# Windowed attention in one score pass: 32-query blocks in five groups, four quads of heads in four row groups, and 128-row tiles around it

### What does this kernel compute?

```python
# x: (8, 512, 128); 16 heads of 8; window: a query sees itself and the 128 keys before it
def spectral(x, theta, phi, theta_noise, phi_noise):
    real = einsum('bti,io->bto', x, cos(theta + theta_noise))
    imag = einsum('bti,io->bto', x, sin(phi + phi_noise))
    return sqrt(real * real + imag * imag)
def attention(x, wq, wk, wv, wo):
    q, k, v = (heads(x @ w) for w in (wq, wk, wv)); q, k = rope(q), rope(k)
    mask = (j <= i) & (i - j <= 128)
    probs = softmax(where(mask, einsum('bqhd,bkhd->bhqk', q, k) * 8 ** -0.5, min))
    return einsum('bhqk,bkhd->bqhd', probs, v).reshape(b, s, -1) @ wo
def block(x):
    h = x + attention(layernorm(x) * g1 + b1, wq, wk, wv, wo)
    n = layernorm(h) * g2 + b2
    return h + (silu(n @ w1) * (n @ w3)) @ w2          # hidden size 352
x = x + 0.5 * spectral(layernorm(x), ...)
x = x + block(layernorm(x))
x = x + 0.5 * spectral(layernorm(x), ...)
```

### What was edited?

Nearly the whole program is rewritten. The rows are worked in tiles of 128 (three units of one, one and two tiles in the front, single tiles behind the attention). The attention takes blocks of 32 queries, with a window of 160 keys each, in five groups of four or three blocks. The partitions of a score bank are four heads times 32 queries, and each of the four quads of heads has its own bank and its own 32 rows of TensorE. The scores are made once: mask, scores, negated maximum (VectorE), the maximum added into the same bank by a matmul, exp (ScalarE), a transpose of 32x32 blocks by VectorE into `prob_T`, and a multiplication with block-diagonal values. `q_heads` and `v_heads` are made by ScalarE with a mask per head. The high and low parts, the selectors, `k_stack` and GpSimd's masking are gone. The swapped projection weights come from the host, and the packed load `qkv_sb` grows from 389 to 716 columns. Each engine's program is a written list of calls.

```diff
-HALVES = 2
-HALF = SEQ // HALVES
-PHASES = HALVES * QUADS
-KEY_BLOCKS = (((0, 0, 2, 0), (1, 1, 1, 2 * P)), ((1, 2, 1, 0), (2, 2, 2, P), (3, 3, 1, 3 * P)))
+TILES = SEQ // P
+BQ = 32
+NJ = SEQ // BQ
+WIN = P + BQ
+VC = 4 * (HD + 1)
+UNITS = ((0, 1), (1, 2), (2, 4))
+GROUPS = ((0, 1, 2, 3), (4, 5, 6), (7, 8, 9), (10, 11, 12), (13, 14, 15))
+COMPLETE = (2, 6, 8, 10)
...
-        k_stack = sb("k_stack", [P, QUADS, 4, SEQ], FP32R)
-        q_stack = sb("q_stack", [P, PHASES, HALF], FP32R)
-        q_shifted = sb("q_shifted", [P, PHASES, HALF], FP32R)
-        v_ones = sb("v_ones", [P, SEQ // P, HEADS, ROWS])
+        rope = sb("rope", [P, 2, SEQ])
+        q_heads = sb("q_heads", [P, NJ, 4, BQ])
+        v_heads = sb("v_heads", [P, NJ, QUADS, VC])
+        nmax = sb("nmax", [P, NG, QUADS, 4], FP32R)
+        prob = sb("prob", [P, QUADS, 4 * P])
+        prob_T = sb("prob_T", [P, QUADS, (NJ + 1) * WIN])
...
...
+            def split_heads(k, c):
+                act.wait_ge(*((roped_dve[0], 1) if k == 0 else (roped_pool[0], k)))
+                lo, hi = UNITS[k]
+                src = rope[:, 0, cols(k)].rearrange("p (j n) -> p j n", n=BQ)
+                activation(q_heads[:, TJ * lo:TJ * hi, c, :], src, ACT.Copy, scale=qmask[:, c:c + 1]).then_inc(heads_act, 1)
...
+            def exp(g, i):
+                act.wait_ge(shifted, QUADS * g + i + 1)
+                if g > 0:
+                    act.wait_ge(turned, QUADS * (g - 1) + i + 1)
+                blocks, cs = layout(g)
+                n = len(blocks) * cs
+                activation(prob[:, i, 0:n], SCORE_BANK[i][:, 0:n], ACT.Exp).then_inc(exp_done, 1)
...
+            def maximum(g, i):
+                dve.wait_ge(scores, QUADS * g + i + 1)
+                blocks, cs = layout(g)
+                n = len(blocks)
+                v.tensor_reduce(nmax[:, g, i, 0:n], SCORE_BANK[i][:, 0:n * cs].rearrange(
+                    "p (j c) -> p j c", c=cs), AX, ALU.max, negate=True).then_inc(max_done, 1)
+
+            def turn(g, i):
+                blocks, cs = layout(g)
+                n = len(blocks)
+                dve.wait_ge(exp_done, QUADS * g + i + 1)
+                j0 = blocks[0]
+                dst = prob_T[:, i, j0 * WIN:(j0 + n) * WIN].rearrange("p (j c) -> p j c", c=WIN)[:, :, WIN - cs:WIN]
+                src = prob[:, i, 0:n * cs].rearrange("p (j c) -> p j c", c=cs)
+                v.transpose(dst, src).then_inc(turned, 1)
...
+            def mask(g, i):
...
+                if g > 0:
+                    pe.wait_ge(exp_done, QUADS * (g - 1) + i + 1)
...
+            def score(g):
...
+                for m, j in enumerate(blocks):
+                    low = max(BQ * j - P, 0)
+                    keys = BQ * (j + 1) - low
+                    for i in range(QUADS):
+                        part = slice(BQ * i, BQ * (i + 1))
+                        ins = mm(SCORE_BANK[i][:, (m + 1) * cs - keys:(m + 1) * cs], q_heads[part, j].rearrange("p c n -> p (c n)"),
+                                 rope[part, 1, low:low + keys], start=False, stop=True, skip_group_check=True)
+                        if m == n - 1:
+                            ins.then_inc(scores, 1)
+
+            def shift(g, i):
...
+                pe.wait_ge(max_done, QUADS * g + i + 1)
+                mm(SCORE_BANK[i][:, 0:n * cs].rearrange("p (j c) -> p j c", c=cs), ident_r[:, :],
+                   nmax[:, g, i, 0:n].unsqueeze(2).to_broadcast([P, n, cs]), start=False, stop=True,
+                   skip_group_check=True).then_inc(shifted, 1)
+
+            def weigh(u):
+                g, a = divmod(u, 2)
...
+                pe.wait_ge(turned, 2 * (u + 1))
...
+                for j in range(first, blocks[-1] + 1):
+                    low, high = max(j, blocks[0]), min(j + 4, blocks[-1]) + 1
+                    col = low * WIN + (j - low + 4) * BQ
+                    to = 2 * P * a + BQ * (SLOT[g] + low - blocks[0])
+                    for b in range(2):
+                        dst = OUT_BANK[2 * BQ * b:2 * BQ * b + VC, to:to + BQ * (high - low)]
+                        ins = mm(dst, v_heads[:, j, 2 * a + b, :], turned_blocks(2 * a + b, col, high - low), start=(j == first),
+                                 stop=True, skip_group_check=True)
                 ins.then_inc(pv_done, 1)
...
-            for slot in range(4 * PHASES):
...
+            score(3)
+            normed2T(0)
+            weigh(4)
+            hidden(0)
+            shift(3, 0)
+            shift(3, 1)
+            shift(3, 2)
+            shift(3, 3)
+            mask(4, 0)
+            weigh(5)
+            mask(4, 1)
+            mask(4, 2)
+            hidden_gate(0)
+            mask(4, 3)
+            score(4)
...
```

More of the change, by code:

```diff
@@ L165, in build @@
[L165 to L173, removed]
+        T2 = [P, TILES, P]
@@ L212, in at, with rows, cols, tile_cols @@
-        def at(name, slot):
-            return PLACE[name] == slot
+        def rows(k):
+            return slice(*UNITS[k])
+        def cols(k):
+            lo, hi = UNITS[k]
+            return slice(lo * P, hi * P)
+        def tile_cols(t):
+            return slice(t * P, (t + 1) * P)
+        def width(k):
+            lo, hi = UNITS[k]
+            return (hi - lo) * P
+        def layout(g):
+            return GROUPS[g], (P if g == 0 else WIN)
+        def turned_blocks(i, start, n):
+            return prob_T[:, i, start:start + n * P].rearrange("p (j c) -> p j c", c=P)[:, :, 0:BQ]
@@ L215, in _, with corners @@
+        def corners(bank, n):
+            first = bank[:, 0:BQ]
+            return bass.AP(first.tensor, first.offset, [first.ap[0], [WIN, n], [P, 2], [1, BQ]])
         @block.sync
         def _(sp):
[L217 to L222, removed]
+            for k in range(len(UNITS)):
+                lo, hi = UNITS[k]
+                src = x[lo * P:hi * P, :].rearrange("(t p) d -> p t d", p=P)
+                sp.dma_start(xt[:, rows(k)], src).then_inc(x_in[k], 16)
+            sp.wait_ge(x_in[len(UNITS) - 1], 16)
@@ L233, in _ @@
+            for t in range(TILES):
+                sp.wait_ge(stored[t], 16)
         @block.gpsimd
@@ new lines, in _ @@
+            turned_x(0)
+            centred_x()
+            sines()
+            turned_x(1)
+            act.preload_act_table_set("natural_log_exp_and_others")
+            act.wait_ge(consts_dve, 5)
+            square()
+            x_ln(0)
+            x_ln(1)
+            x_exp(0)
+            mag_ln(0)
+            centred_weights()
+            mag_exp(0)
+            turned_x(2)
+            x_ln(2)
+            x_exp(1)
+            square(1)
+            x_exp(2)
+            yn_ln(0)
@@ new lines, in _ @@
+            y_ln(0)
+            yn_exp(0)
+            mag_ln(1)
+            y_exp(0)
+            square(2)
+            mag_exp(1)
+            normedT(0)
+            mag_ln(2)
+            yn_ln(1)
+            mag_exp(2)
+            yn_exp(1)
+            split_heads(0, 0)
+            split_heads(0, 1)
+            split_heads(0, 2)
+            y_ln(1)
+            y_exp(1)
+            normedT(1)
+            yn_ln(2)
+            y_ln(2)
+            yn_exp(2)
+            y_exp(2)
@@ new lines, in _ @@
+            exp(0, 0)
+            spread_values(0, 0)
+            exp(0, 1)
+            normedT(2)
+            exp(0, 2)
+            exp(0, 3)
+            split_heads(1, 0)
+            split_heads(1, 1)
+            split_heads(1, 2)
+            split_heads(1, 3)
+            spread_values(0, 1)
+            spread_values(0, 2)
+            spread_values(0, 3)
+            split_heads(2, 0)
+            split_heads(2, 1)
+            split_heads(2, 2)
+            split_heads(2, 3)
+            o_copy(0)
@@ new lines, in _ @@
+            exp(1, 0)
+            exp(1, 1)
+            exp(1, 2)
+            exp(1, 3)
+            spread_values(1, 0)
+            spread_values(1, 1)
+            spread_values(1, 2)
+            spread_values(1, 3)
+            attn_T(0)
+            exp(2, 0)
+            exp(2, 1)
+            exp(2, 2)
+            exp(2, 3)
+            h_ln(0)
+            h_exp(0)
+            normed2T(0)
+            exp(3, 0)
+            exp(3, 1)
+            sigmoid_exp(0)
+            exp(3, 2)
@@ new lines, in _ @@
+            exp(3, 3)
+            o_copy(1)
+            sigmoid_ln(0)
+            sigmoid_out(0)
+            exp(4, 0)
+            exp(4, 1)
+            turned_x2(0)
+            exp(4, 2)
+            o_copy(2)
+            square_2(0)
+            exp(4, 3)
+            x2_ln(0)
+            mag2_ln(0)
+            x2_exp(0)
+            mag2_exp(0)
+            attn_T(1)
+            o_copy(3)
+            attn_T(2)
+            h_ln(1)
+            h_exp(1)
+            attn_T(3)
+            h_ln(2)
@@ L730, in _ @@
-            normalise(PHASES - 1)
-            sum_x2(0)
-            residual(1)
-            norm2(1)
-            power(1, 0)
+            rotate(0, 0)
+            rope_first(0)
```

(237 more changed lines are left out.)

1236 lines of the change are left out of this document (538 added, 698 removed).

### What did one profiled run look like?

The page is one execution under the profiler, slowest core; times in us unless marked ns, Lnnn a source line. Parts: engine busy times, 40 slices in busy tenths (PEclk is TensorE's granted clock), DMA queues, the critical chain, the costliest instruction groups (busy, mean ns, idle before and its releaser), DMA issues.

```text
span 120.5 us, 1732 instructions; the slowest of 8 cores (118.3 to 120.5 us)
## 1 busy us (share of the span) xinstructions
PE 92.7 (77%) x612; PEld 65.0 (54%) x612; DVE 69.1 (57%) x186; ACT 54.9 (46%) x130; POOL 40.8 (34%) x59
## 2 busy tenths in 40 slices
PE   0820399999888459999997989799799859885820
PEld 0300247555466349877784868578568446472500
DVE  0299995537649972099379356946613405748311
ACT  2100054584486404147953695354560951766250
POOL 7999500005700203038175317505270180000000
PEclk9996556999999975599999999999999999999997
DMA  2994000000000000000000000000000000001001
GB/s 65 217 293 144 0 0 0 0 0 0 3 0 8 0 0 0 0 0 0 5 0 3 0 0 5 0 0 0 5 0 0 0 0 0 5 0 46 0 0 44
DMA packets 1817, 2.54 MB, mean 21 GB/s; under 512 B 144, under 2 KB 1296, under 8 KB 1808
## 3 DMA queue, kind: packets, MB, share of 16 engines
q1 hardware_dynamic: 1376, 1.70, 5.1%
q10 hardware_dynamic: 432, 0.72, 2.1%
HBM read 2.17 MB, written 0.26 MB: 20 GB/s over the span
## 4 chain that ended last, share of the span: by engine, by line
PE 48%; DVE 28%; ACT 12%; DMA 4%; issue 3%; POOL 2%; DVEq 0%
PE ps L755 9%; DVE xc L517 7%; DVE k_stack L605 6%; PE ps L787 4%; PE ps L771 4%; DVE maxima L616 4%; DMA xt<-x 4%; PE ps L924 3%; PE ps L800 3%; PE ps L869 3%; PE ps L837 3%; PE ps L830 3%; ACT sig L318 3%; PE ps L749 3%; PE ps L886 2%
## 5 line engine op out<-in xcount | busy, mean ns | idle before, releaser
L286 POOL TENSOR_SCALAR_AFFINE_SELECT prob<-prob 128x512 f32<-128x512 f32 (+1 forms) x32 | 18.1, 589 | 37.6 <-ACT prob L318 37.6
L755 PE MATMUL ps<-window_mask,ident_b 128*128 128x512 bf16 x78 | 23.3, 428 | 3.4 <-POOL window_mask L245 3.4
L318 ACT ACTIVATE prob<-ps 128x384 f32<-128x384 f32 (+1 forms) x32 | 17.1, 545 | 17.2 <-PE ps L869 16.9
L837 PE MATMUL ps<-k_stack,q_stack 128*128 128x128 f32 (+1 forms) x64 | 18.0, 366 | 0.0
L616 DVE TENSOR_REDUCE maxima<-ps 128x2 fp32r<-128x512 f32 x16 | 11.0, 690 | 9.3 <-PE ps L837 9.2
L869 PE MATMUL ps<-q_shifted,k_stack 128*128 128x256 f32 (+1 forms) x80 | 15.9, 298 | 0.3 <-ACT prob L318 0.3
L830 PE MATMUL ps<-window_mask,ident_b 128*128 128x384 bf16 (+1 forms) x32 | 11.9, 371 | 4.5 <-DVE maxima L614 3.3
L755 PEld LDWEIGHTS ps<-window_mask,ident_b 128*128 128x128 bf16 x78 | 8.0, 108 | 11.1 <-POOL window_mask L245 3.4
L869 PEld LDWEIGHTS ps<-q_shifted,k_stack 128*128 128x128 f32 x80 | 12.2, 198 | 2.5 <-issue 0.8
L837 PEld LDWEIGHTS ps<-k_stack,q_stack 128*128 128x128 f32 x64 | 12.4, 200 | 0.4
L613 DVE TENSOR_REDUCE maxima<-ps 128x1 fp32r<-128x128 f32 x16 | 4.6, 286 | 8.6 <-PE ps L837 8.5
(11 more groups left out here) (106 smaller groups left out, 157.9 us busy)
## 6 DMA issues: line engine op xcount, KB each, us to landing
late_sb<-late SPq DMA_DIRECT2D x1, 640.0 KB, 9.7
cos_sin<-tables SPq DMA_DIRECT2D x1, 512.0 KB, 7.6
raw<-angles ACTq DMA_DIRECT2D x1, 256.0 KB, 4.2
xt<-x SPq DMA_DIRECT2D x2, 128.0 KB, 5.1
sel_raw<-selectors ACTq DMA_DIRECT2D x1, 256.0 KB, 10.0
out<-x SPq DMA_DIRECT2D x2, 128.0 KB, 2.1
qkv_sb<-qkv ACTq DMA_DIRECT2D x1, 194.5 KB, 6.0
```

Source lines behind the costliest of these rows:

```text
L286: ins = g.affine_select(out=a, in_=a, compare_op=ALU.is_ge, fill=0.0, base=0, pattern=[[0, 2], [0, a.shape[2]], [sign, P]], channel_multip ...
L318: return nc.scalar.activation(*a, **k)
L755: mm(bank, ident_b[:, :], window_mask[:, 0:4].rearrange("p b n -> p (b n)"), start=True, stop=True)
L837: ins = mm(bank[:, col:col + m], q_stack[:, ph, t * P:(t + 1) * P], k_stack[:, c, i, low_key:low_key + m], start=False, stop=True, skip_gr ...
```

### What were the times without the change?

| | |
|---|---|
| time, median of 3 runs | 122.06 us (122.03 to 122.16) |
| span of the profiled execution, slowest core | 120.5 us (cores 118.3 to 120.5) |
| busy PE, weight loads, DVE, ACT, POOL | 92.7, 65.0, 69.1, 54.9, 40.8 us |
| chain that ended last | PE 48%, DVE 28%, ACT 12%, DMA 4%, issue 3% |

### What was expected?

The prediction took VectorE to bound the attention: scores from near 28 us, five groups 33 us plus 4 us of delay, last exp near 65, end 25, so 90 us of span and 91 us of time, range 82 to 102.

### Did it help?

Change in run time: -43.1%.

The kernel after takes 69.39 us (median of 5 runs, 69.23 to 69.92) against 122.06 us: a ratio of 0.569, interval 0.567 to 0.571.

The account below looks back on a forecast made before the run.

Parts of the forecast that it names:

- The attention stage, forecast at 37 us: Attention, first scores to last exp: from near 28 us to near 65 us, five groups 33 us plus another 4 us.
- loop of 6 us for a group: Attention, one group: mask and scores 1.5 us, four maxima 2.8, one shift 0.3, one exp 0.6, hand-overs 0.8.
- work between VectorE's operations: Attention: rotations and tile work between VectorE's 5.2 us of maxima and transposes per group make it 6 to 7 us.
- the heads and values of the later rows: Attention: these hold up the first two groups by another 4 us.
- VectorE for the limit: Attention: VectorE's maxima and transposes sum to 5.2 us per group; TensorE gets less to do, with half the score columns gone.
- The front, forecast to end at 28 us: Before the attention: scores start near 28 us, as there are no stacks and only one tile must be ready.
- The end, forecast unchanged at 25 us: After the last exp: shorter steps on 128 columns, but three tiles behind one another, leave it at 25 us.
- The way to the slower side: Attention: row groups run in turn, transposes cost 1.5 us, groups take 13 us, time 124 us; chance of slower 0.04.

### Why was the prediction right in direction and wrong in size?

**The main cause.** The attention shrank from 62.2 to 30.0 us, and most of what could be measured of this is TensorE's work on the scores: one pass instead of two, and matmuls in four groups of 32 rows that overlap. With both undone in the kernel after (scores twice, and one quad of four heads after the other) the attention stage took 49.5 us again and the kernel 91.7 us instead of 69.4. So in the new layout these two are worth 19.5 us, against the 32.2 us that the stage lost. Singly they cost 7.7 us (scores twice) and 7 us (quads in turn). The other 12.7 us of the stage are argued from the traces and not isolated: the selector matmuls and serial stacking copies are gone, TensorE's idle time went from 6.4 us to 0.2, and its granted clock, 0.87 in a part of the stage (0.81 on six of the eight cores), is 1.00. With the 7.6 us of a stall in the front, 27 of the 52.7 us are shown by runs.

**The direction, and which stage would give most: right.** The prediction said that the attention stage would lose most by a single pass in few wide groups, and it did: 32.2 of 52.5 us of the span.

**The attention stage, forecast at 37 us: too long by 7.** Its loop of 6 us for a group, from mask, scores, maxima, shift and exp, was close: the scores of the five groups started at 16.4, 23.3, 28.4, 33.9 and 40.2 us, 6.0 us apart. But the prediction then raised it to 6.6 us for work between VectorE's operations, 3 us too much over five groups, and added 4 us for the heads and values of the later rows. The second start came 6.9 us after the first, and the mean stayed 6.0, so at most about 1 us of that addition is in the trace. The five groups took 30.0 us. That the loop of 6 us fits is in part luck: it was meant as the length of a chain of steps through one bank, while TensorE had 29.8 us of work for the five groups, which is 6.0 us each.

**What bounds that stage: half wrong.** The prediction held VectorE for the limit and said that TensorE would get less to do. Maxima and transposes took 0.65 and 0.66 us, against 0.69 and 0.6 forecast, and VectorE was busy for 28.5 of 30.0 us; but TensorE was busy for 29.8. An added 7.5 us of TensorE work lengthened the kernel by 7.7 us and left TensorE full, with VectorE idle for 9 of 37.5 us, so TensorE sets the pace. VectorE is the next limit, 1.5 us behind by busy time; no run took work from TensorE or gave VectorE more. The product with the values alone, 0.98 us for two quads, costs it as much as the scores of all four.

**The front, forecast to end at 28 us: the largest miss, 11.6 us.** The prediction took off only the stacks and the wait for a second tile. It put a term at nothing that a line of the page shows: the centring operations of VectorE had a mean of 4028 ns, against 0.3 to 0.4 us for other such operations of that size.

```profile
L517 DVE TENSOR_SCALAR xc<-xt,mv 128x128 f32<-128x128 f32 x4 | 8.4, 4028 | 0.1
```

Two of the four lasted 7.9 us on the path while GpSimd zeroed two large tensors (6.9 and 1.8 us), and the change removes both tensors. With such zeroings put back into the kernel after, a tensor-scalar operation of 0.29 us took 7.33 us, the first scores came at 23.4 instead of 16.4 us, and the kernel took 77.0 us. So 7.6 us of the gain are this stall. Taken out of the kernel before alone, with the larger tensor zeroed by ScalarE instead, it gave 3.0 us, since ScalarE's copies then stood in the path.

The rest of the front's 17.2 us, 9.6 us, was not isolated. One tile ahead instead of two, a ready-made swapped weight, no split and no selectors are part of it. So, it seems, are the idle matmuls (`keep_warm`) that the kernel before queues between the steps of its front: about 10 us of the chain that ended last, against 0.9 us on the slowest core of the kernel after and 3.2 us on another. The last twelve held TensorE until 32.06 us, while `low`, the later of the operands of the matmuls behind them, was written by 30.19:

```profile
29.31 2.75 PE L755 MATMUL ps<-window_mask,ident_b 128*128 128x512 bf16 x12
29.64 0.55 DVE L594 TENSOR_TENSOR low<-roped,high 128x256 fp32r<-128x256 f32 x1 [0.48 <-ACT high L318]
```

**The end, forecast unchanged at 25 us: 21.6.** Four single tiles seem to overlap better than was allowed for, although the granted clock was lower (0.88 against 0.97). This was not tried by a run and its cause stays open.

**The way to the slower side** needed row groups that do not overlap, transposes of 1.5 us and groups of 13 us. The transposes took 0.66 us, and with the row groups in turn the kernel was still at 76.3 us.

**What the kernel before hid.** Taking its first score pass out gave 5.2 us, with TensorE's granted clock at 0.75 and then 0.65 in the attention instead of 0.87 and 1.00; with one idle matmul in each freed slot 8.3 us; taking out only VectorE's reductions 8 to 10 us. Taking the mask matmuls out on top of that gave nothing: the last exp came at about 85 us either way, and the granted clock from 33 to 60 us fell to 0.81 on all cores. Waits for maxima, stacking copies, TensorE's work and its clock lay so close together there that the removal of one brought the next forward. The expectation that the first pass alone was worth 20 us fell. That the gain needed a layout in which nothing of the kind stands behind the scores is an inference from these runs; none removes all of it from the kernel before.

### What carries over to other kernels?

When one operation's mean in the table is ten times that of its like, look at what GpSimd does beside it before you cost a change: here a zeroing far ahead of its use stalled a VectorE operation to its end, on the path. A stage in which several limits lie within some microseconds of each other gives little for any one part; price a rewrite by its new loop, engine by engine, and add nothing for delays that no row shows. Look at idle matmuls that are queued between the steps of a chain as well: they are busy time that can hold back the next step. Issue matmuls on 32 rows so that neighbours use different row groups; in turn they took 2.1 times as long here.

### What did the runs show of the hardware that was not expected?

- A VectorE tensor-scalar operation of 0.29 us that met two back-to-back zeroings on GpSimd (6.92 and 1.80 us) lasted 7.33 us, to the end of the second; it did not get in between them. Two VectorE operations with two tiles as operands ran beside the first zeroing in 0.29 and 0.28 us, as without it.
- Neighbours in four different row groups made the 12 score matmuls of a group 2.1 times as fast (1.03 against 2.15 us), not four times.
- With the first score pass left out of the kernel before, TensorE's granted clock in the second half of the attention was 0.65 on the slowest cores and 0.76 to 0.79 on the others, against 1.00. One idle bf16 matmul per slot in the same kernel raised it to 0.88 to 0.94 and made the kernel 3.1 us faster, from 116.9 to 113.8 us.
- The transposes of 32x32 blocks cost VectorE as much as a reduction of the same size: 657 and 654 ns for 480 columns.
